# Block maxima and root steps written to PSUM, strided reads in the weight copies, and new orders and banks in a macaron block with FP4 layers

### What does this kernel compute?

```python
def fp4_quant_dequant(x):                     # blocks of 16 along the last axis
    scale = jnp.maximum(jnp.max(jnp.abs(xb), axis=-1, keepdims=True) / 6.0, 1e-12)
    idx = jnp.searchsorted(_MID, jnp.abs(xb / scale))
    return (_GRID[idx] * jnp.sign(xb) * scale).reshape(shape)

def fp4_linear(x, w):
    return jnp.einsum('bsk,nk->bsn', fp4_quant_dequant(x), fp4_quant_dequant(w))

def ffn(x):                                   # widths 128 -> 352 -> 128
    return fp4_linear(silu(fp4_linear(x, w_gate)) * fp4_linear(x, w_up), w_down)

def attn(x):                                  # 16 query heads, 4 key heads, 8 wide, causal
    q, k, v = split(x @ w_qkv)
    q, k = rope(l2_norm(q)), rope(l2_norm(k)) # t / (sqrt(sum(t*t)) + 1e-10)
    ...
    return softmax(q k^T / sqrt(8)) v @ w_o

x = x + 0.5 * ffn(layernorm(x))               # x: (8, 512, 128) f32
x = x + attn(layernorm(x))
x = x + 0.5 * ffn(layernorm(x))
```

### Which lines change?

The outputs of the block maxima (21 reductions) move from SBUF to PSUM, behind the 128 to 384 columns that the magnified values of the same quantisation use in their bank. Of the eleven results of each norm's chain of roots, six (sums, the three estimates of the root, the norm and its inverse) move to PSUM, in a bank of NORM_BANK, and five stay in SBUF. The norming of queries and keys, which reads the inverse, is on VectorE in all four tiles, and GpSimd's versions of it are gone. The copies of the transposed gate and up weights write rows of SBUF in one piece and read PSUM with a stride, where they read in pieces and wrote with a stride. On ScalarE's queue the one-row load of the up weights goes ahead of the first tile of x and no longer behind the large load. All five orders and all bank tables are new; some steps change their engine (shown by the letters of the signals: G GpSimd, V VectorE, A ScalarE).

```diff
--- before.py
+++ after.py
-    W_BANK = (6, 3, 5)
-    WBIG_BANK = (2, 5, 1)
-    CW_BANK = (2,)
-    X0_BANK = (0, 0, 1, 1)
...
+    W_BANK = (4, 0, 7)
+    WBIG_BANK = (1, 5, 1)
+    CW_BANK = (1,)
+    X0_BANK = (2, 0, 4, 6)
...
+    NORM_BANK = (3, 6, 3, 0)
...
-        wmax, wscale, winv = (sb(n, 3 * WB) for n in ("wmax", "wscale", "winv"))
+        wscale, winv = (sb(n, 3 * WB) for n in ("wscale", "winv"))
...
-        xmax, xscale, xinv, xscale_r = (sb(n, UNITS * XB) for n in ("xmax", "xscale", "xinv", "xscale_r"))
+        xscale, xinv, xscale_r = (sb(n, UNITS * XB) for n in ("xscale", "xinv", "xscale_r"))
...
-        hmax, hscale, hinv = (sb(n, NT * HB) for n in ("hmax", "hscale", "hinv"))
+        hscale, hinv = (sb(n, NT * HB) for n in ("hscale", "hinv"))
...
-        ss, nrme, rinv = (sb(n, NT * HK) for n in ("ss", "nrme", "rinv"))
-        ry0, rg0, re0, ry1, rg1, re1, rcv, rg2 = (sb(n, NT * HK) for n in (
-            "ry0", "rg0", "re0", "ry1", "rg1", "re1", "rcv", "rg2"))
...
+        behind = lambda n, at, w: psum[:, n * 512 + at:n * 512 + at + w]
+
+        ss, rg0, rg1, rg2, nrme, rinv = (lambda t, at=at: behind(NORM_BANK[t], at * HK, HK) for at in range(6))
+        roots = sb("roots", 5 * NT * HK)
+        ry0, re0, ry1, re1, rcv = (lambda t, at=at: cols(roots, at * NT + t, HK) for at in range(5))
...
-        s_xdeq = Signal("x_quantised", "GGGGVGGG")
+        s_xdeq = Signal("x_quantised", "G" * 8)
-        s_hdiv = Signal("h_divided", "GGGGGGGVVG")
+        s_hdiv = Signal("h_divided", "G" * 10)
-        s_hdeq = Signal("h_quantised", "GVVGGGGGVV")
+        s_hdeq = Signal("h_quantised", "GGGVGGVGGG")
-        s_xrs = Signal("x_scale_back", "GGGGVVVG")
+        s_xrs = Signal("x_scale_back", "G" * 8)
-        s_hTe = Signal("h_evacuated", "AAAAAAAVAV")
+        s_hTe = Signal("h_evacuated", "AVAAAAAAAV")
-        s_xout = Signal("out_ready", "AAAV")
+        s_xout = Signal("out_ready", "AVVA")
-        s_rot = Signal("rotated", "GVGV")
+        s_rot = Signal("rotated", "VGGG")
-        s_kn = Signal("k_normed", "VVGV")
+        s_kn = Signal("k_normed", "VVVV")
-        s_qn = Signal("q_normed", "GVGG")
+        s_qn = Signal("q_normed", "VVVV")
-        s_klo = Signal("k_low", "GVVV")
+        s_klo = Signal("k_low", "VGGV")
-        s_kTe = Signal("kT_evacuated", "AVVV")
+        s_kTe = Signal("kT_evacuated", "VVVV")
...
-                   lambda n: weight(wt, n, FP), lambda n: weight(wmax, n, WB), lambda n: weight(wscale, n, WB),
+                   lambda n: weight(wt, n, FP),
+                   lambda n: behind(WBIG_BANK[n], FP, WB)[0:(WP, WP, P)[n]], lambda n: weight(wscale, n, WB),
...
-        by_chunk = lambda ap, n: ap if n == 2 else ap.rearrange("k (c p) -> k c p", p=P)[:, :, 0:WP]
-        by_row = lambda ap, n: ap if n == 2 else ap[:, 0:FC * WP].rearrange("k (p c) -> k c p", c=FC)
+        by_chunk = lambda ap, n: ap if n == 2 else ap.rearrange("k (c p) -> k p c", p=P)[:, 0:WP, :]
+        by_row = lambda ap, n: ap if n == 2 else ap[:, 0:FC * WP].rearrange("k (p c) -> k p c", c=FC)
...
-                   lambda u: cols(xt, u % NT, D), lambda u: cols(xmax, u, XB), lambda u: cols(xscale, u, XB),
+                   lambda u: cols(xt, u % NT, D), lambda u: behind(XBIG_BANK[u], D, XB), lambda u: cols(xscale, u, XB),
...
-                   lambda p: piece(ht, p), hidden_blocks(hmax), hidden_blocks(hscale), hidden_blocks(hinv),
+                   lambda p: piece(ht, p), lambda p: behind(HBIG_BANK[p], FF, PIECES[p][2] // BLK), hidden_blocks(hscale), hidden_blocks(hinv),
...
-            identity(); attention_constants(); divide_blocks(qw, 0); root_x(0); divide_blocks(qw, 1); back_x(0)
-            dequantise(qw, 0); dequantise(qx, 0); root_x(1); dequantise(qw, 1); back_x(1); root_x(2); root_x(3)
-            dequantise(qx, 1); back_x(2); divide_blocks(qw, 2); dequantise(qx, 2); back_x(3); dequantise(qx, 3)
...
-            divide_blocks(qh, 9); dequantise(qh, 7)
+            identity(); attention_constants(); divide_blocks(qw, 0); root_x(0); back_x(0); divide_blocks(qw, 1)
+            dequantise(qw, 0); dequantise(qx, 0); divide_blocks(qw, 2); root_x(1); dequantise(qw, 1); back_x(1)
+            dequantise(qx, 1); root_x(2); back_x(2); dequantise(qx, 2); root_x(3); back_x(3); dequantise(qw, 2)
...
+            root_x(7); divide_blocks(qh, 5); back_x(7); dequantise(qx, 7); divide_blocks(qh, 6); dequantise(qh, 4)
+            dequantise(qh, 5); divide_blocks(qh, 7); divide_blocks(qh, 8); divide_blocks(qh, 9); dequantise(qh, 7)
+            dequantise(qh, 8); dequantise(qh, 9)
...
             def load_weights():
                 whole = FC * (WP - 1)
+                act.dma_start(last_rows(wraw, 1), last_row(w_up)).then_inc(l_up, 16)
                 act.dma_start(x[:, 0:D], x_in[0:P, :]).then_inc(l_x0, 16)
                 act.dma_start(wraw[0:WP - 1, FP:2 * FP],
                               w_up[0:whole, :].rearrange("(p c) k -> p (c k)", c=FC)).then_inc(l_up, 16)
-                act.dma_start(last_rows(wraw, 1), last_row(w_up)).then_inc(l_up, 16)
...
+            evac_x0(1); evac_x0(2); evac_x0(3); magnify(qw, 1); square_x(1); evac_w(0); square_x(2); evac_x(0)
+            magnify(qx, 1); magnify(qw, 2); magnify(qx, 2); square_x(3); evac_w(1); silu(0); evac_x(1)
+            magnify(qx, 3); silu(1); evac_x(2); silu(2); magnify(qh, 0); evac_x(3); evac_wqkv(); magnify(qh, 1)
...
-            def block_max(q, n):
+            def free(emptied):
+
+                for raised, count in emptied:
+                    dve.wait_ge(raised, count)
+
+            def block_max(q, n, *emptied):
...
-            def sums_qk(t):
+            def sums_qk(t, *emptied):
                 dve.wait_ge(*s_sq.done(t))
-                dve.tensor_reduce(cols(ss, t, HK), heads(cols(sq, t, HK * HD)), axis=AX, op=ALU.add).then_inc(s_ss.of(t), 1)
+                free(emptied)
+                dve.tensor_reduce(ss(t), heads(cols(sq, t, HK * HD)), axis=AX, op=ALU.add).then_inc(s_ss.of(t), 1)
...
             def root_start(t):
                 dve.wait_ge(*s_guess.done(t))
-                dve.tensor_tensor(cols(rg0, t, HK), cols(ss, t, HK), cols(ry0, t, HK), ALU.mult).then_inc(s_rg0.of(t), 1)
+                dve.tensor_tensor(rg0(t), ss(t), ry0(t), ALU.mult).then_inc(s_rg0.of(t), 1)
...
-            block_max(qx, 0); block_max(qw, 1); block_scale(qx, 0); block_scale(qw, 1); block_inverse(qx, 0)
-            block_inverse(qw, 1); divide_blocks(qx, 0); round_sum(qw, 0); round_sum(qx, 0); code(qw, 0); code(qx, 0)
-            block_max(qx, 1); round_sum(qw, 1); block_max(qx, 2); code(qw, 1); block_scale(qx, 1)
...
+            block_max(qx, 0); block_scale(qx, 0); block_inverse(qx, 0); block_max(qw, 1); divide_blocks(qx, 0)
+            block_scale(qw, 1); round_sum(qw, 0); block_inverse(qw, 1); code(qw, 0); round_sum(qx, 0)
+            block_max(qw, 2, s_wcode.done(0)); code(qx, 0); block_scale(qw, 2); block_max(qx, 1, s_x0Te.done(3))
+            block_inverse(qw, 2); block_scale(qx, 1); round_sum(qw, 1); block_max(qx, 2); block_inverse(qx, 1)
+            code(qw, 1); block_scale(qx, 2); divide_blocks(qx, 1); block_inverse(qx, 2); block_max(qx, 3)
...
-            block_max(qh, 8); block_max(qh, 9); block_inverse(qh, 7); block_scale(qh, 8); divide_blocks(qh, 7)
-            block_scale(qh, 9); block_inverse(qh, 8); block_inverse(qh, 9); divide_blocks(qh, 8); round_sum(qh, 7)
-            code(qh, 7); round_sum(qh, 8); round_sum(qh, 9); code(qh, 8); code(qh, 9); dequantise(qh, 8)
-            dequantise(qh, 9); evac_h(7); evac_h(9); evac_out(3)
...
+            dequantise(qh, 6); hidden(8); block_max(qh, 7); block_max(qh, 8); block_scale(qh, 7); block_scale(qh, 8)
+            block_inverse(qh, 7); hidden(9); block_inverse(qh, 8); block_max(qh, 9, s_hT.done(5), s_hTe.done(5))
+            block_scale(qh, 9); block_inverse(qh, 9); round_sum(qh, 7); round_sum(qh, 8); code(qh, 7); code(qh, 8)
+            round_sum(qh, 9); code(qh, 9); evac_out(1); evac_out(2); evac_h(9)
...
+            pe.wait_ge(ident_made, 1); keep_clock(4, 2); transpose_x0(0); keep_clock(1, 0); centre_x0(0)
+            keep_clock(5, 0); transpose_x0(1); transpose_x0(2, s_sqv.done(0), s_xdiv.done(0)); transpose_x0(3)
+            centre_x0(1); centre_x0(2); keep_clock(2, 4); transpose_w(0); centre_x0(3)
+            transpose_x(0, s_wTe.done(0)); gate(0, s_xdiv.done(1)); transpose_w(1, s_xdiv.done(2)); keep_clock(1, 4)
+            transpose_x(1); up(0); gate(1); transpose_x(2); up(1, s_wcode.done(2)); gate(2); transpose_w(2)
+            centre_wqkv(s_hid.done(1)); transpose_x(3, s_silu.done(2)); up(2); up(3); gate(3, s_hcode.done(0))
...
+            residual(5, s_hTe.done(4)); down(4); attended(1); down(5); residual(6); attended(2); down(6)
+            transpose_h(7, s_hcode.done(8)); transpose_h(8, s_hmag.done(9), s_hcode.done(9)); transpose_h(9)
             residual(7); attended(3); down(7); down(8); down(9)
```

(113 more changed lines are left out.)

118 lines of the change are left out of this document (15 added, 103 removed).

### Where does the old version spend its time?

The page is one execution under the profiler, slowest core; times in us unless marked ns, Lnnn a source line. Parts: engine busy times, 40 slices in busy tenths (PEclk is TensorE's granted clock), DMA queues, the critical chain, the costliest instruction groups (busy, mean ns, idle before and its releaser), DMA issues.

```text
span 77.9 us, 1429 instructions; the slowest of 8 cores (75.8 to 77.9 us)
## 1 busy us (share of the span) xinstructions
PE 66.3 (85%) x397; PEld 41.9 (54%) x397; DVE 59.6 (76%) x224; ACT 53.9 (69%) x133; POOL 41.5 (53%) x87
## 2 busy tenths in 40 slices
PE   0999589889897994599699999979999997899980
PEld 0888264536556872365335264326523564597970
DVE  0109999799999988975899886394917889999950
ACT  0532869749949576377999989898999266465620
POOL 6504898955774967652357780390133046656300
PEclk9999999999999999759999999999999999999999
DMA  0875000000000000000000000000000000001021
GB/s 1 203 152 159 0 0 0 0 0 8 0 8 4 0 0 0 0 0 0 0 0 0 0 8 0 0 0 0 4 0 0 0 8 0 0 0 34 0 67 34
DMA packets 1975, 1.35 MB, mean 17 GB/s; under 512 B 320, under 2 KB 1968, under 8 KB 1968
## 3 DMA queue, kind: packets, MB, share of 16 engines
q1 hardware_dynamic: 1688, 1.02, 5.2%
q10 hardware_dynamic: 280, 0.25, 1.2%
HBM read 1.00 MB, written 0.26 MB: 16 GB/s over the span
## 4 chain that ended last, share of the span: by engine, by line
PE 40%; DVE 27%; issue 15%; POOL 12%; ACT 2%; POOLq 0%; DVEq 0%
PE psum L953 10%; PE psum L941 6%; PE psum L915 3%; DVE h L644 3%; DVE hmax L559 3%; PE psum L895 3%; DVE ht L580 2%; PE psum L961 2%; PE psum L858 2%; POOL ha L318 2%; PE psum L867 2%; POOL hq L324 2%; PE psum L927 2%; PE psum L849 2%; PE psum L903 2%
## 5 line engine op out<-in xcount | busy, mean ns | idle before, releaser
L522 ACT ACTIVATE probs<-psum 128x1024 f32<-128x1024 f32 x20 | 19.2, 1032 | 1.4 <-PE psum L941 1.4
L795 PE MATMUL psum<-ident 128*128 128x128 f32 x42 | 9.2, 351 | 1.9 <-POOL ident L304 1.9
L953 PE MATMUL psum<-probs,v_sb 128*32 128x512 f32 x80 | 9.6, 598 | 0.1
L795 PEld LDWEIGHTS psum<-ident 128*128 128x128 f32 x42 | 8.0, 261 | 2.5 <-POOL ident L304 1.9
L331 POOL TENSOR_TENSOR rstd<-vareps,half 128x1 f32<-128x1 f32 x8 | 4.4, 550 | 7.8 <-ACT square L479 7.8
L318 POOL TENSOR_TENSOR ha<-h,hinv 128x352 f32<-128x352 f32 (+1 forms) x8 | 5.8, 732 | 4.9 <-DVE hinv L569 4.9
L398 POOL TENSOR_SCALAR_AFFINE_SELECT probs<-probs 128x1024 f32<-128x1024 f32 x6 | 6.5, 1093 | 2.8 <-ACT probs L522 2.8
L849 PE MATMUL psum<-wT,xT 128*128 128x352 f32 (+2 forms) x20 | 6.6, 430 | 1.0 <-ACT xT L444 0.6
L858 PE MATMUL psum<-wT,xT 128*128 128x352 f32 (+2 forms) x20 | 6.5, 414 | 0.1
L941 PE MATMUL psum<-qT,kT 32*128 32x512 f32 x40 | 5.7, 482 | 0.8 <-DVE kT L596 0.7
L430 ACT ACT_TABLE_LOAD x3 | 3.8, 1283 | 2.8 <-issue 2.8
(11 more groups left out here) (136 smaller groups left out, 174.7 us busy)
## 6 DMA issues: line engine op xcount, KB each, us to landing
out<-x_out SPq DMA_DIRECT2D x4, 64.0 KB, 1.5
x<-x_in SPq DMA_DIRECT2D x1, 192.0 KB, 5.0
wraw<-in_L_ffn_w_down SPq DMA_DIRECT2D x1, 176.0 KB, 4.9
wraw<-in_L_ffn_w_gate SPq DMA_DIRECT2D x1, 175.5 KB
wraw<-in_L_ffn_w_up ACTq DMA_DIRECT2D x1, 175.5 KB
wqkv_sb<-in_L_attn_w_qkv SPq DMA_DIRECT2D x1, 96.0 KB, 4.7
x<-x_in ACTq DMA_DIRECT2D x1, 64.0 KB, 3.1
wo_sb<-in_L_attn_w_o SPq DMA_DIRECT2D x1, 64.0 KB, 4.1
```

Source lines behind the costliest of these rows:

```text
L522: act.activation(probs[:, at:at + PAIR * J * P], psum[:, first:first + PAIR * 512], ACT.Exp, scale=ATT_SCALE).then_inc(s_exp.of(n), 1)
L795: pe.matmul(bank(place, P), ident[:, :], ident[:, :], start=True, stop=True)
L953: ins = pe.matmul(bank(PV_BANK[t])[g * ROWS:(g + 1) * ROWS, :], cols(v_sb, kt * G + g, ROWS), group_probs(m, g), start=m == FIRST_STEP[t], ...
```

### How long did it take before?

| | |
|---|---|
| time, median of 3 runs | 79.55 us (79.23 to 79.95) |
| the profiled execution | 79.61 us, its slowest core's span 77.9 us (core 4; all cores 75.8 to 77.9) |
| busy: PE / PEld | 66.3 us (85%) / 41.9 us (54%) |
| busy: DVE / ACT / POOL | 59.6 us (76%) / 53.9 us (69%) / 41.5 us (53%) |
| granted TensorE clock | 1.000 on five cores, 0.978 on cores 3, 4 and 5 |
| chain that ended last | PE 40%, DVE 27%, issue 15%, POOL 12%, ACT 2% |

### What happened to the run time?

New time over old: 0.974, so faster.

The kernel takes 77.36 us (median of 4 runs, 77.20 to 77.64) against 79.39 us: a ratio of 0.974 (95% interval 0.967 to 0.980). Ratios compare undisturbed runs; that matters for one experiment (x first), where two of four runs, each with one core at a mean clock of 0.977, took 76.8 and 77.0 us and only the other two, at 75.3, count.

The account below looks back on a forecast made before the run. No engine was taken to bound the whole kernel; VectorE sets the pace where the change acts, above all from 22 to 32 us. Terms: 0.15 + 0.5 - 0.15 = 0.5 us less, 79.55 to 79.0 us, range 77.5 to 80.4.

Parts of the forecast that it names:

- three small terms: Whole kernel: 0.15 us saved by weight copies, 0.5 by results in PSUM, 0.15 lost on the final chain.
- the term for the results in PSUM: VectorE's root links and scales: each 0.03 us shorter, 1.3 us of VectorE, of which about 0.5 us would count.
- The start: First quantisations: x's first scale 0.54 us earlier, the up weight later by about as much, together zero.
- The weight copies: ScalarE's two strided copies: from 654 ns to near 472, 0.36 us, with 0.1 to 0.2 us before the first hidden tile.
- about balances: VectorE takes norming of three query tiles and one key tile, gives low parts and a dequantisation to GpSimd; no size.
- the orders bring zero: New orders: x's first scale 0.54 us earlier, the up weight put back by about as much, sum zero.
- the strongest way to the other side: Bank-bound maxima wait, later up weight holds first hidden tile: two 0.6 us waits, 80.7 us; over 1% slower: 0.26.
- The other half: Block maxima bound to banks wait for earlier readers, one of two waits of some 0.6 us.
- loss of 0.1 to 0.2 us at the very end: Final chain: GpSimd dequantises the small pieces at 403 ns where VectorE took 283, adding 0.1 to 0.2 us.

### Why was the prediction wrong?

The forecast was 79.0 us in a range of 77.5 to 80.4, as a sum of three small terms. The kernel takes 77.36 us, against 79.39 before. The direction was right; 0.55 us less was forecast and 2.0 were measured.

**The main cause is where the small results lie.** In the kernel before, VectorE's root steps on 128x20 elements have all their operands in SBUF. Those with two inputs there, and the first guess, a `tensor_scalar` with one input and two constants, often wait until a running GpSimd operation ends. A step of 0.17 us took 0.71 (26.89 to 27.60 us, GpSimd's dequantisation until 27.57). With an input in PSUM the same step takes 0.17 to 0.18 us in the middle of a GpSimd operation. With the maxima and roots of the new kernel put back in SBUF and nothing else changed, it took 78.81 us: the placement is worth 1.5 us by the medians, 2.2% by the ratios. The roots carry 1.8% of that (78.33 us with them alone put back), the maxima 0.3% (77.44 us), which is within the noise of the times. In the traces the maxima's part is plainer: the scale step that reads a maximum of 22 columns takes 270 ns in the mean from SBUF and 173 from PSUM. In the old kernel, with its old orders, moving the roots of three tiles to PSUM brought 2.9% (77.01 us); some 1.6 us of that is the placement, and the rest that the clock no longer fell.

The Trainium skill, SBUF — State Buffer, Who interferes with whom, describes this: VectorE and GpSimd share one pair of SBUF ports; a VectorE instruction with two SBUF inputs contends with a GpSimd instruction that reads SBUF, one with at most one SBUF input outside the two-port modes does not, and whichever starts first holds the ports for its whole length. By that rule a root step with one of its two inputs in PSUM should never wait. The traces agree: 174 and 179 ns in the mean of four, against 304 and 324 before, and no such step of the new kernel took more than 0.19 us on any core. One thing differs, and the measurement decides: inside GpSimd's product on 128x1 elements, 0.54 us long in the profile, a root step with both inputs in SBUF took its 0.18 us and did not wait. The same section of the Trainium skill also lists `tensor_scalar` among the operations that can use both ports; here one on 128x20 took 1.08 us in SBUF behind GpSimd's masking, and 0.24 us elsewhere.

**The step that failed: the term for the results in PSUM.** The prediction took nearly all of a root step's 0.18 us as a fixed cost, assumed that each link would get 0.03 us shorter with a result in PSUM, and put the whole at 0.5 us. It took two rows of 0.18 us as typical and looked for a shorter latency. There is none: the undisturbed step takes 0.17 us in both places, and the sums of the squares even 316 ns in the mean against 309. What PSUM removes is a wait, of 0.1 to 0.5 us in most cases, that strikes some of the steps. The trace of before had it in plain view: groups of two-input steps of equal shape with means from 206 to 324 ns, and single rows of 0.50, 0.52 and 0.71 us beside others of 0.17. The term was put at 0.5 us and measured 1.5.

**A term that was not in the sum: the clock.** On three of eight cores the granted clock stood at 0.50 for about 3 us after TensorE had stopped for 1.14 and 0.81 us with one 0.33 us product between. The time is that of the slowest core, so this counts in full. With eight idle products in those stops and no other change the kernel before took 78.10 us, 1.3% less, with the clock at 1.000 on all cores. The new kernel has no such pair of stops: from 24 to 36 us none there is longer than 0.5 us, and with its small results in SBUF it stops once, for 0.84 us, and kept its clock in nine of ten runs (one core of the tenth shows 0.978). The old kernel with its roots in PSUM stops for 0.42 and 0.45 us and has a clock of 0.998 or more. In 26 further runs of the kernel before, 2 to 7 cores stand below 0.98, not always the same ones, and the slowest core is always one of them. The prediction took no account of the 0.978. The Trainium skill, TensorE: Matmul & The Clock Gate, Part 1, says that an idle array is gated to 1.2 GHz; the level of 0.50 in the rows agrees, though the array here was not idle throughout.

**The start was priced at zero and is a loss.** The prediction traded a weight's maximum against x's chain and did not price the new order of the loads. The one-row load now ahead of x takes 1.30 us to issue, so x is issued at 2.15 instead of 0.81 us. With x first again the new kernel took about 75.3 us in two runs, a ratio to before of 0.950 instead of 0.974: the new load order costs some 1.9 us. (Two more runs, each with one core at a mean clock of 0.977, took 76.8 and 77.0 us; by the median of all four the cost is 1.3 us.) Of the 1.9, 1.37 us are the later first gate product in the median core. The rest goes with the scatter, since x's first transpose then starts anywhere from 4.5 to 6.4 us and the slowest core counts; x is issued at 2.0 to 2.15 us on all of them, so the scatter arises behind the issue, and why stays open.

**The weight copies** went from 654 to 468 ns each, as forecast (472 was expected). Whether they moved the end was not tried alone.

**That VectorE's new work and the work it gives away "about balances", and that the orders bring zero, held only in part.** With the placement taken out of it, the new orders, banks and weight copies are worth 0.55 us in the median core from the first gate product to the end: 0.9 lost up to the first hidden tile, 1.7 won between the projections (before, VectorE copied the last tile out at 30.61 us on core 0, when TensorE had been done with it since 28.66; after, at 30.65 us on core 6, 0.4 us behind TensorE's end), 1.1 lost in the attention, and 0.7 won at the end (0.8 lost, 1.5 won). The first of these losses is half of what the prediction had as the strongest way to the other side, that the later up weight holds the first hidden tile: the copy of that weight ends 1.7 us behind the start of the first gate product, not 0.8, and the first up product starts 0.14 us after it. The other half, maxima that wait for their banks, does not show: VectorE stands idle before a maximum only at the start, once for the first weight and once for the first centred x. (That counter-case, 80.7 us, lay outside the range that was given.) The forecast's loss of 0.1 to 0.2 us at the very end did not show: GpSimd's small dequantisations do take 404 ns, but the last stretch is 1.45 us shorter. The parts of the new orders were not run one by one, so which call earned what stays open.

**The sum, by ratios of 79.3 us:** placement -1.7, clock -1.0, load order +1.9 us, which leaves -1.3 us for the orders and the copies, to make the measured -2.1. The median core's trace shows 0.55 us of that; the other 0.75 is a remainder that no run shows. The terms were each measured in one of the two kernels, and the load order's by two runs, so they need not add up exactly.

### What carries over to other kernels?

When a group of equal small VectorE operations has a mean well over its shortest row, look in the timeline for a GpSimd operation that ends 0.03 us before the long rows do. The cure here was to give one input a home in PSUM, in banks that had room behind their data. Before reading a difference of a few per cent, compare the granted clock core by core, and put a few idle products where TensorE stops for a microsecond. Issue first on a queue the load that the longest chain waits for: here a one-row load ahead of it took 1.30 us to issue, where the tile of x took 0.39 to 0.41.

### What did the runs show of the hardware?

- A VectorE step with two SBUF inputs, or a `tensor_scalar` in SBUF, that starts inside a larger GpSimd operation mostly ends 0.03 us after it: 0.43, 0.50, 0.55, 0.71 and 1.08 us for steps of 0.17 to 0.24. Inside GpSimd's 128x1 products, 0.54 us long in the profile, such steps took 0.18 us. The profile counts the wait as busy, so 3.3 us of VectorE's busy time went away by moving results of 6 to 24 columns.
- The clock fell to 0.50 on three of eight cores and not on the others, with the same program and stops of the same length (core 0 stopped 1.15 and 0.80 us and kept 1.00). It cost each of the three 1.2 to 1.4 us up to the first score, and 1.0 to 1.2 us up to the end.
- A load of one row repeated three times took 1.30 us to issue as the first on ScalarE's queue (1.16 on four of eight cores), and 0.79 us as the third.
- ScalarE's copy with a strided read of PSUM took 468 ns for 354 columns, where the contiguous one takes 472 for 384; the strided write to SBUF took 654.
